# Where the key's norm, the values and the first query group are prepared in a three-layer attention kernel

## Chip, cores and metric

One core of one Trainium2 chip runs the whole program. The metric is the device time of one execution in microseconds, lower is better.

## The reference

The input x is 2 sequences of 512 rows and 128 columns. Four blocks each add their result to x: a mixture of eight experts with two chosen per row, and three layers of causal attention with 16 query heads of 64 columns that share one key and one value head. The first attention layer has no normalised queries or keys and a given bias; the second and third normalise them and get their bias from a small position network. What one of the later attention layers computes, cut to what matters:

```python
xn = ln(x, g_norm)
q = (xn @ Wq).reshape(b, n, HEADS, DIM_HEAD).transpose(0, 2, 1, 3)
kv = xn @ Wkv
k, v = (kv[..., :DIM_HEAD], kv[..., DIM_HEAD:])
q = l2norm(q) * q_scale
k = l2norm(k) * k_scale
sim = jnp.einsum('bhid,bjd->bhij', q, k) * SCALE
sim = jnp.where(causal, neg, sim + attn_bias)
attn = jax.nn.softmax(sim, axis=-1)
out = jnp.einsum('bhij,bjd->bhid', attn, v)
out = out.transpose(0, 2, 1, 3).reshape(b, n, HEADS * DIM_HEAD)
return ln(out @ Wout, g_out)
```

A null key and a null value, the same for all rows, are put ahead of k and v (left out above).

## The kernel before

The 1024 rows are 8 tiles of 128. One tile of one layer is a **step**: layers have steps 0 to 7, step s is tile s // 2 of sequence s % 2, and its scores have width 128 * (s // 2 + 1), so 128, 128, 256, 256, 384, 384, 512, 512. Steps follow one another through the three attention layers, 24 in all. In the code the loop of a layer runs over s = 2 to 9, where 8 and 9 are steps 0 and 1 of the next layer. A step has 16 heads. In the narrow steps (0 to 3) two heads go together, in the wide steps (4 to 7) one at a time.

For each head PE makes the scores (queries times keys, twice: `q_stack` with the rounded part of the split keys, `q_ones` with the low part and the mask), DVE adds the bias and takes the maximum (`logits`), ACT takes the exponential, PE transposes the probabilities three heads later, ACT or DVE copies them, and five heads later PE multiplies them by `values` (`times_values`, four heads at a time, signal `av_ready`). The score banks are two, so the scores of a head wait for the logits of the head before the last one.

Between the heads of step s all engines also prepare the tile m of step s + 1, and finish step s - 1. At which head an engine does which piece stands in the tables `TENSOR_AT_...`, `SCALAR_AT_...` and `VECTOR_AT_...`, one set for wide and one for narrow steps. Each engine works through its own list in order, and waits on semaphores. The pieces that matter here:

- PE: `project_kvn` and `project_q` write keys, values and queries of m to the two `misc` banks. `project_q` of the second half waits for `kvn_sb`. `keys_t` turns the split keys (waits `k_split_ready`), `queries_t` the split queries. `reciprocals_wide` (the operation on `r_b`) waits until both query halves have left their bank. `project_output` needs `null_wt` and `o_t` of step s - 1.
- ACT: `raw_queries` copies half the queries to `q_raw` and squares them into `q_n`.
- DVE: `keys_values` (lines 939 to 946) copies keys and values to `kvn` and sums the key's squares into column 0 of `sumsq`. `query_squares` sums each head's squares; its first half takes the key's column along. `split_keys` (lines 956 to 972) copies `values`, scales the key by `r_norm` and splits it in two parts.
- POOL: `queries` takes the power -0.5 of `sumsq` (the root, line 497), scales and splits the queries, one half after the other. Behind them come `output_rstd`, `input_rstd`, in the first layer's odd steps also `causal` (line 533), then `spread_reciprocals` and four times `queries_ones` (line 519), the copy of a query group that the scores of the next step wait for.

In `split_keys` DVE waits for `norm_ready`, which is the root of the first query half with the key, and for tiles from the ninth on also for `av_ready`: `values` may be overwritten only when the step before the running one has used up the old ones.

```python
if m.c >= STEPS:
    dve.wait_ge(av_ready, m.count(GROUPS, -GROUPS))
dve.tensor_copy(values[:, m.c % BATCH, m.c % STEPS // BATCH, 0:DH], kvn[:, DH:KV])
if m.normalises():
    dve.wait_ge(norm_ready, m.normed(2, 1))
```

## Time and profile before

| what | us |
|---|---|
| median of 3 runs | 698.44 |
| lowest and highest of them | 694.92, 704.04 |
| the profiled execution | 690.07 |
| its span, first to last instruction | 688.3 |

The profile is one execution, 8.4 us under the median. A row of a timeline has the start in us, the duration in us, the engine, the line, the operation, output<-input, the shape and the count; in brackets stands how long the engine stood idle ahead of it and whom it waited for ("issue": for nothing that the profile shows). POOL is GpSimd, DVE VectorE, ACT ScalarE, PE TensorE.

### The profile page before, as it was taken

Reading aid. Unit: us, or ns where it says so; the run is one execution under the profiler, and the core shown is the slowest. Engines: PE = TensorE matmul, PEld = TensorE weight load, DVE = VectorE, ACT = ScalarE, POOL = GpSimd, SP = SyncE. Lnnn points to the kernel's source line nnn. Section 1 sums busy time; section 2 is a strip of 40 time slices with the busy share of each in tenths; the row PEclk is TensorE's granted clock in tenths of the full one; section 3 lists DMA queues with packets and bytes.
Section 4 is the critical chain, followed back from the end, with each engine's and each line's share of the span. In section 5 each row is a group of like instructions: output and inputs, shape, how many; then the busy total and the mean of one; then the engine's idle time right before and its main releaser. Section 6 shows DMA issues by size and latency. Waiting matters only on the chain.

```text
span 688.3 us, 13788 instructions
## 1 busy us (share of the span) xinstructions
PE 620.7 (90%) x4190; PEld 463.0 (67%) x4190; DVE 518.7 (75%) x1767; ACT 466.3 (68%) x1321; POOL 314.9 (46%) x372
## 2 busy tenths in 40 slices
PE   7987966998999999889889999999888989999996
PEld 3556644776776777657667777777655766777774
DVE  3763568777767768788898887877888888787763
ACT  2535544677777787677668668787667867868762
POOL 4232245335324244675666355453766465456200
PEclk9999987999999999999999999999999999999999
DMA  6800406986984100600000000000000000000000
GB/s 164 251 5 1 123 0 160 173 98 178 199 116 179 67 0 5 242 1 1 1 1 1 1 1 1 2 1 2 1 1 6 5 4 2 4 6 2 5 1 8
DMA packets 26920, 34.82 MB, mean 51 GB/s; under 512 B 4816, under 2 KB 15440, under 8 KB 26848
## 3 DMA queue, kind: packets, MB, share of 16 engines
q1 hardware_dynamic: 21424, 25.01, 11.2%
q10 hardware_dynamic: 5424, 8.93, 10.2%
q8 instruction: 35, 0.57, 0.3%
q14 instruction: 37, 0.30, 0.1%
HBM read 25.03 MB, written 8.91 MB: 49 GB/s over the span
## 4 chain that ended last, share of the span: by engine, by line
PE 62%; DVE 15%; issue 11%; ACT 9%; POOL 1%; DMA 1%; ACTq 1%; DVEq 0%; POOLq 0%
PE bank L1200 49%; PE bank L1384 10%; ACT probs L681 3%; DVE probs L1014 3%; PE bank L1426 1%; ACT q_n L653 1%; ACT probs_t L695 1%; DVE o_t L1051 1%; DVE k_split L970 1%; ACT o_t L672 1%; ACT bias L604 1%; DMA m_b<-in_b_t 1%; DVE xn L936 1%; DVE values L960 1%; ACT q_stack L664 1%
## 5 line engine op out<-in xcount | busy, mean ns | idle before, releaser
L681 ACT ACTIVATE probs<-probs,neg_max 128x128 f32<-128x128 f32 (+3 forms) x384 | 215.2, 563 | 84.1 <-DVE neg_max L1014 82.8
L1014 DVE CUSTOM_DVE_ANT_0 probs<-bank,bias,neg_null 128x128 f32<-128x128 f32 (+3 forms) x384 | 202.5, 547 | 91.6 <-PE bank L1200 86.6
L1200 PE MATMUL bank<-keys,q_stack 128*128 128x128 f32 (+3 forms) x384 | 155.6, 417 | 11.6 <-issue 10.4
L695 ACT COPY probs_t<-bank 128x512 f32<-128x512 f32 (+2 forms) x216 | 110.9, 515 | 75.7 <-PE bank L1384 75.2
L1384 PE MATMUL bank<-ident,probs 128*128 128x128 f32 x960 | 153.6, 275 | 1.3 <-ACT probs_t L695 0.9
L1200 PE MATMUL bank<-probs_t,values 128*64 128x256 f32 x960 | 125.5, 391 | 12.2 <-DVE o_t L1051 9.0
L1384 PEld LDWEIGHTS bank<-ident,probs 128*128 128x128 f32 x960 | 116.9, 140 | 18.9 <-issue 1.7
L1200 PE MATMUL bank<-keys,q_ones 128*128 128x128 f32 (+3 forms) x384 | 120.3, 325 | 0.0
L1200 PEld LDWEIGHTS bank<-keys,q_stack 128*128 128x128 f32 x384 | 74.5, 194 | 40.5 <-issue 37.0
L1200 PEld LDWEIGHTS bank<-probs_t,values 128*64 128x64 f32 x960 | 61.3, 137 | 49.5 <-issue 20.4
L1200 PEld LDWEIGHTS bank<-keys,q_ones 128*128 128x128 f32 x384 | 74.3, 193 | 11.3 <-issue 11.3
L681 ACT ACTIVATION_READ_ACCUMULATOR probs<-probs,neg_max 128x1 f32 x384 | 74.2, 193 | 0.0
L519 POOL CAST q_ones<-q_stack 64x512 fp32r<-64x512 f32 x96 | 56.0, 611 | 37.8 <-ACT q_stack L664 37.8
L487 POOL TENSOR_TENSOR y_rstd<-y_var,rsqrt_power 128x1 f32<-128x1 f32 x24 | 14.2, 593 | 128.1 <-DVE y_var L1063 128.1
L497 POOL TENSOR_TENSOR r_norm<-sumsq,norm_power 128x9 f32<-128x9 f32 (+1 forms) x32 | 55.2, 1725 | 29.4 <-DVE sumsq L953 28.9
L526 POOL COPY r_b<-r_denom 128x512 f32<-128x512 f32 x48 | 29.4, 612 | 84.3 <-DVE null_w L1043 84.3
L1200 PE MATMUL bank<-ident_r,q_split 128*128 128x128 f32 x384 | 54.8, 280 | 4.6 <-ACT q_stack L664 3.4
L1200 PEld LDWEIGHTS bank<-ident_r,q_split 128*128 128x128 f32 x384 | 47.7, 191 | 11.5 <-issue 11.5
L1200 PE MATMUL bank<-w_o,o_t 128*128 128x128 f32 x384 | 49.6, 284 | 5.0 <-DVE null_wt L1055 4.7
L664 ACT CAST q_stack<-bank 128x512 fp32r<-128x512 f32 x96 | 51.1, 582 | 4.3 <-PE bank L1200 4.1
L1200 PE MATMUL bank<-w_q,xn_t 128*128 128x512 f32 x96 | 52.4, 628 | 0.1
L1200 PEld LDWEIGHTS bank<-w_o,o_t 128*128 128x128 f32 x384 | 45.8, 196 | 9.2 <-DVE o_t L1051 5.5
(153 smaller groups left out, 903.7 us busy)
## 6 DMA issues: line engine op xcount, KB each, us to landing
rel_bias<-m_bias ACTq DMA_DIRECT2D x2, 4096.0 KB, 46.2
bias<-rel_bias SPq DMA_DIRECT2D x2, 4096.0 KB, 14.1
bias<-in_attn_bias SPq DMA_DIRECT2D x1, 4096.0 KB, 35.0
bias<-in_attn_bias SPq DMA_DIRECT2D x1, 3072.0 KB, 29.9
bias<-in_attn_bias SPq DMA_DIRECT2D x1, 2048.0 KB, 9.6
bias<-in_attn_bias SPq DMA_DIRECT2D x1, 1024.0 KB, 11.3
w_q<-in_w_q SPq DMA_DIRECT2D x1, 1024.0 KB, 5.5
x_res<-in_x SPq DMA_DIRECT2D x2, 256.0 KB, 5.7
```

Of the source, the lines that this page charges most:

```text
L487: pool.tensor_tensor(y_rstd[:], y_var[:], rsqrt_power[:, 0:1], ALU.pow).then_inc(y_rstd_ready, 1)
L497: pool.tensor_tensor(r_norm[:, a:b], sumsq[:, a:b], power, ALU.pow).then_inc(norm_ready, 1)
L519: pool.tensor_copy(q_ones[0:DH, b, hs, :], q_stack[0:DH, b, hs, :]).then_inc(q_ones_ready, 1)
L526: pool.tensor_copy(r_b[:, hs, :], r_denom[:, hs].unsqueeze(2).to_broadcast([P, HALF, DH])).then_inc(r_spread, 1)
L604: act.activation(m_h[:, i, :], m_h[:, i, :], ACT.Identity, bias=m_shift[:, i:i + 1], scale=m_rstd[:, i:i + 1]).then_inc(m_norm_ready, 1)
L653: act.activation(squares, misc[half][:], ACT.Square).then_inc(q_sq_sb, 1)
L664: act.copy(q_stack[:, b, hs, :].rearrange("p h c -> p (h c)"), misc[g % 2][:]).then_inc(q_ready, 1)
L681: act.activation(probs[:, i % RING, cols], probs[:, i % RING, cols], ACT.Exp, bias=neg_max[:, s % BATCH, h:h + 1], scale=-1.0, accum_out=s ...
L695: act.copy(probs_t[:, i % T_RING, 0:n * w], probs_t_bank[i % 2][:, 0:n * w]).then_inc(copied_scalar, 1)
L1014: dve.tensor_tensor_reduce(probs[:, i % RING, cols], scores_ps[i % 2][:, cols], part[:, h, :], -1.0, neg_null[:, s % BATCH, h:h + 1], ALU. ...
L1200: return pe.matmul(to, stationary, moving, start=start, stop=stop, skip_group_check=True)
L1384: ins = pe.transpose(probs_t_bank[i % 2][:, P * c:P * (c + 1)], probs[:, i % RING, P * c:P * (c + 1)], ident[:])
```

## The change

Five edits go together.

1. The key's root is taken on its own. `keys_values` floors column 0 of `sumsq` and signals `k_sumsq_ready`; POOL's new `key_length` takes its power ahead of the query halves. `query_squares` and the root of the first half have 8 columns instead of 9. `split_keys` waits for `k_norm_ready`.
2. `split_keys` moves from head 10 to head 8 in wide steps and from head 7 to head 5 in narrow ones.
3. The copy to `values` moves from `split_keys` to `keys_values` (head 2 or 3), ahead of the copy to `kvn`. It reads the PSUM bank instead of `kvn`, and the wait for `av_ready` goes with it.
4. ACT squares the queries first and copies them second. There are two signals, `q_sq_sb` for the squares and `q_raw_sb` for the copy, and whoever waited for the bank to come free now waits for `q_raw_sb`.
5. In narrow steps POOL copies the first query group (`queries_ones(m, 0)`) between `output_rstd` and `input_rstd`, and `spread_reciprocals` of the running step goes behind the other three groups.

```diff
 SCALAR_AT_NARROW = dict(input_t=0, raw_queries=(3, 5), r_wide=(6, 7), queries_t=(12, 13, 14, 15))
-VECTOR_AT_WIDE = dict(keys_values=2, normalize=(6, 8), query_squares=(4, 6), split_keys=10, null_weights_t=9, keys_t=10,
+VECTOR_AT_WIDE = dict(keys_values=2, normalize=(6, 8), query_squares=(4, 6), split_keys=8, null_weights_t=9, keys_t=10,
                       output_stats=11, input_stats=12, null_scores=14, add_output=15, input_norm=13)
-VECTOR_AT_NARROW = dict(keys_values=3, normalize=(7, 8), query_squares=(4, 6), split_keys=7, null_weights_t=8, keys_t=10,
+VECTOR_AT_NARROW = dict(keys_values=3, normalize=(7, 8), query_squares=(4, 6), split_keys=5, null_weights_t=8, keys_t=10,
                         output_stats=12, input_stats=13, null_scores=14, add_output=15, input_norm=14)
...
 
-                a, b = (0, 1 + HALF) if half == 0 else (1 + HALF, 1 + HEADS)
                 h0, h1 = half * HALF, (half + 1) * HALF
+                a, b = 1 + h0, 1 + h1
 
                 if m.normalises():
                     pool.wait_ge(sumsq_ready, m.normed(2, half + 1))
                     power = pick(norm_power, m.of_layer())[:, a:b]
                     pool.tensor_tensor(r_norm[:, a:b], sumsq[:, a:b], power, ALU.pow).then_inc(norm_ready, 1)
                     pool.wait_ge(norm_ready, m.normed(2, half + 1))
+                    pool.wait_ge(q_raw_sb, m.count(2, half + 1))
                     pool.tensor_tensor(q_n[:, h0:h1, :], q_raw[:, h0:h1, :],
                                        r_norm[:, 1 + h0:1 + h1].unsqueeze(2).to_broadcast([P, HALF, DH]),
                                        ALU.mult).then_inc(q_scaled, 1)
                     pool.wait_ge(q_scaled, m.normed(2, half + 1))
                 else:
-                    pool.wait_ge(q_sq_sb, m.count(2, half + 1))
+                    pool.wait_ge(q_raw_sb, m.count(2, half + 1))
                 given = q_n if m.normalises() else q_raw
...
 
+            def key_length(m):
+                pool.wait_ge(k_sumsq_ready, m.normed(1, 1))
+                pool.tensor_tensor(r_norm[:, 0:1], sumsq[:, 0:1], norm_power[:, 0, 0:1], ALU.pow
+                                   ).then_inc(k_norm_ready, 1)
+
             def queries_ones(m, g):
...
                 m, after = Step(layer, s + 1), Step(layer, s + 2)
+                pairs = lot(lots_of(s)[0])[1] == 2
                 if s >= 1:
                     spread_reciprocals(Step(layer, s - 1), 1)
                 if m.exists():
+                    if m.normalises():
+                        key_length(m)
                     for half in range(2):
                         queries(m, half)
                 if s >= 1:
                     output_rstd(Step(layer, s - 1))
                 if after.exists():
+                    if pairs:
+                        queries_ones(m, 0)
                     input_rstd(after)
                 if layer == 0 and s % 2 == 1 and s // 2 + 1 < ROWS:
                     causal(s // 2 + 1)
-                spread_reciprocals(Step(layer, s), 0)
+                if not pairs:
+                    spread_reciprocals(Step(layer, s), 0)
                 if m.exists():
-                    for g in range(GROUPS):
+                    for g in range(1 if pairs else 0, GROUPS):
                         queries_ones(m, g)
+                if pairs:
+                    spread_reciprocals(Step(layer, s), 0)
                 if layer == 0 and s == 0:
...
                 if m.normalises():
-                    act.copy(raw, misc[half][:])
                     act.activation(squares, misc[half][:], ACT.Square).then_inc(q_sq_sb, 1)
-                else:
-                    act.copy(raw, misc[half][:]).then_inc(q_sq_sb, 1)
+                act.copy(raw, misc[half][:]).then_inc(q_raw_sb, 1)
 
...
                 dve.wait_ge(kvn_ps, m.count(1, 1))
+                if m.c >= STEPS:
+                    dve.wait_ge(av_ready, m.count(GROUPS, -GROUPS))
+                dve.tensor_copy(values[:, m.c % BATCH, m.c % STEPS // BATCH, 0:DH], misc[1][:, DH:KV])
                 dve.tensor_copy(kvn[:], misc[1][:, 0:PROJ]).then_inc(kvn_sb, 1)
                 dve.wait_ge(kvn_sb, m.count(1, 1))
                 if m.normalises():
                     link(dve.tensor_tensor_reduce(k_sq[:], kvn[:, 0:DH], kvn[:, 0:DH], 1.0, 0.0,
                                                   ALU.mult, ALU.add, sumsq[:, 0:1]))
+                    dve.tensor_scalar(sumsq[:, 0:1], sumsq[:, 0:1], NORM_FLOOR, None, ALU.max
+                                      ).then_inc(k_sumsq_ready, 1)
 
             def query_squares(m, half):
-                a, b = (0, 1 + HALF) if half == 0 else (1 + HALF, 1 + HEADS)
-                dve.wait_ge(q_sq_sb, m.count(2, half + 1))
+                a, b = 1 + half * HALF, 1 + (half + 1) * HALF
+                dve.wait_ge(q_sq_sb, m.normed(2, half + 1))
                 squares = q_n[:, half * HALF:(half + 1) * HALF, :]
-                link(dve.tensor_reduce(sumsq[:, 1 + half * HALF:b], squares, AX_X, ALU.add))
+                link(dve.tensor_reduce(sumsq[:, a:b], squares, AX_X, ALU.add))
                 dve.tensor_scalar(sumsq[:, a:b], sumsq[:, a:b], NORM_FLOOR, None, ALU.max
                                   ).then_inc(sumsq_ready, 1)
 
             def split_keys(m):
 
-                if m.c >= STEPS:
-                    dve.wait_ge(av_ready, m.count(GROUPS, -GROUPS))
-                dve.tensor_copy(values[:, m.c % BATCH, m.c % STEPS // BATCH, 0:DH], kvn[:, DH:KV])
                 if m.normalises():
-                    dve.wait_ge(norm_ready, m.normed(2, 1))
+                    dve.wait_ge(k_norm_ready, m.normed(1, 1))
                     link(dve.scalar_tensor_tensor(out=k_n[:], in0=kvn[:, 0:DH], scalar=r_norm[:, 0:1],
...
                 if Step(n.layer, n.c + 2).exists():
-                    pe.wait_ge(q_sq_sb, Step(n.layer, n.c + 2).count(2, half + 1))
+                    pe.wait_ge(q_raw_sb, Step(n.layer, n.c + 2).count(2, half + 1))
```

The other waits for `q_sq_sb` on PE become waits for `q_raw_sb` in the same way.

DVE in the last step of the first attention layer (wide, head 2): `kvn` holds the projected keys and values, `k_sq` the key's squares, and the ISA rows with `probs` are logits. Before:

```order
L1023 COPY probs_t<-bank 128x512 [waits av_ready,probs_t_ready]
L942 COPY kvn<-bank 128x144 [waits kvn_ps]
L945 ISA k_sq,sumsq<-kvn 128x64 [waits kvn_sb]
L945 ISA sumsq 128x1
L1014 ISA probs,neg_max<-bank,bias,neg_null 128x512 [waits probs_t_ready,scores_ready,vector_link]
L1014 ISA neg_max 128x1
L1038 TENSOR_TENSOR denom<-sums,null_p 128x8 [waits null_p_ready,probs_ready]
```

and now:

```order
L1038 COPY probs_t<-bank 128x512 [waits av_ready,probs_t_ready]
L957 COPY values<-bank 128x64 [waits av_ready,kvn_ps]
L958 COPY kvn<-bank 128x144
L961 ISA k_sq,sumsq<-kvn 128x64 [waits kvn_sb]
L961 ISA sumsq 128x1
L963 TENSOR_SCALAR sumsq<-sumsq 128x1 [waits vector_link]
L1029 ISA probs,neg_max<-bank,bias,neg_null 128x512 [waits probs_t_ready,scores_ready]
L1029 ISA neg_max 128x1
```

The copy to `values` stands ahead of that to `kvn`, with the wait for `av_ready`, and the logits of head 3 stand behind it.

DVE in step 3 of the second attention layer, heads 6 and 7 before (`o_t` is the output of the step before, being scaled; `k_n` the scaled key):

```order
L1014 ISA probs,neg_max<-bank,bias,neg_null 128x256
L1014 ISA neg_max 128x1
L952 TENSOR_REDUCE sumsq<-q_n 128x8 [waits q_sq_sb]
L953 TENSOR_SCALAR sumsq<-sumsq 128x8 [waits vector_link]
L1030 TENSOR_TENSOR null_arg<-neg_null,neg_max 128x8 [waits logits_ready]
L1051 TENSOR_TENSOR o_t<-bank,o_t 128x512 [waits av_ready,r_wide_sb]
L960 COPY values<-kvn 128x64
L963 SCALAR_TENSOR_TENSOR k_n<-kvn,r_norm,k_factor 128x64 [waits norm_ready]
L970 CAST k_split<-k_n 128x128 [waits k_t_ps,vector_link]
L971 TENSOR_TENSOR k_split<-k_n,k_split 128x64 [waits vector_link]
L1014 ISA probs,neg_max<-bank,bias,neg_null 128x256 [waits probs_t_ready,scores_ready]
```

and the same stretch now, from head 5 on:

```order
L970 TENSOR_REDUCE sumsq<-q_n 128x8 [waits q_sq_sb]
L971 TENSOR_SCALAR sumsq<-sumsq 128x8 [waits vector_link]
L978 SCALAR_TENSOR_TENSOR k_n<-kvn,r_norm,k_factor 128x64 [waits k_norm_ready]
L985 CAST k_split<-k_n 128x128 [waits k_t_ps,vector_link]
L986 TENSOR_TENSOR k_split<-k_n,k_split 128x64 [waits vector_link]
L1029 ISA probs,neg_max<-bank,bias,neg_null 128x256 [waits probs_t_ready,scores_ready]
L1029 ISA neg_max 128x1
L1029 ISA probs,neg_max<-bank,bias,neg_null 128x256
L1029 ISA neg_max 128x1
L970 TENSOR_REDUCE sumsq<-q_n 128x8 [waits q_sq_sb]
L971 TENSOR_SCALAR sumsq<-sumsq 128x8 [waits vector_link]
```

The three instructions of the key have moved ahead of the logits of heads 6 and 7 and wait for the key's own root; `values` is gone from here.

POOL in step 1 of the first attention layer, from the root of the output's variance on (`bias` with AFFINE_SELECT is `causal`). Before:

```order
L487 TENSOR_TENSOR y_rstd<-y_var,rsqrt_power 128x1 [waits y_var_ready]
L456 TENSOR_TENSOR rstd<-var_eps,rsqrt_power 128x1 [waits var_ready]
L533 AFFINE_SELECT bias<-bias 128x16x128 [waits bias_in1]
L526 COPY r_b<-r_denom 128x512 [waits r_wide_ps,r_ready]
L519 COPY q_ones<-q_stack 64x512 [waits q_ready] x4
L477 TENSOR_TENSOR q_n<-w_q,null_kl 128x1024 [waits tables_made,late_in,null_kl_made]
L526 COPY r_b<-r_denom 128x512 [waits r_wide_ps,r_ready]
```

and now:

```order
L488 TENSOR_TENSOR y_rstd<-y_var,rsqrt_power 128x1 [waits y_var_ready]
L526 COPY q_ones<-q_stack 64x512 [waits q_ready]
L457 TENSOR_TENSOR rstd<-var_eps,rsqrt_power 128x1 [waits var_ready]
L540 AFFINE_SELECT bias<-bias 128x16x128 [waits bias_in1]
L526 COPY q_ones<-q_stack 64x512 [waits q_ready] x3
L533 COPY r_b<-r_denom 128x512 [waits r_wide_ps,r_ready]
L478 TENSOR_TENSOR q_n<-w_q,null_kl 128x1024 [waits tables_made,late_in,null_kl_made]
L533 COPY r_b<-r_denom 128x512 [waits r_wide_ps,r_ready]
```

One of the four group copies has moved ahead of `rstd` and of `causal`, and `r_b` behind the other three.

## Rows read from the trace of the kernel before

**Rows 1.** The page: busy time by engine.

```profile
PE 620.7 (90%) x4190; PEld 463.0 (67%) x4190; DVE 518.7 (75%) x1767; ACT 466.3 (68%) x1321; POOL 314.9 (46%) x372
```

**Rows 2.** Stretches: us, busy PE, PEld, DVE, ACT, POOL (instructions), PEclk, DMA share, GB/s.

```profile
298.00:320.00 22.00, 18.38 (x116) 13.94 (x116) 19.25 (x71) 14.14 (x52) 13.93 (x16) 0.92 0.01 2
...
418.00:448.00 30.00, 30.00 (x208) 22.53 (x209) 23.31 (x72) 24.19 (x61) 14.69 (x18) 1.00 0.01 2
```

**Rows 3.** Who waited for whom on PE, whole run: us in total, times, longest.

```profile
PE bank L1200 <- issue: 11.0, 14, 2.8
...
PE bank L1200 <- DVE k_split L971: 4.8, 9, 0.8
```

**Rows 4.** Timeline of PE, step 3 of the second attention layer and its end.

```profile
352.74 0.44 PE L1200 MATMUL bank<-ident_r,k_split 128*128 128x128 f32 x2 [0.45 <-DVE k_split L971]
...
354.43 2.02 PE L1200 MATMUL bank<-w_o,o_t 128*128 128x128 f32 x16 [0.28 <-DVE null_wt L1055]
...
362.24 0.41 PE L1200 MATMUL bank<-keys,q_stack 128*128 128x384 f32 x1 [0.39 <-issue]
```

**Rows 5.** Timeline of POOL, the same step.

```profile
350.77 1.32 POOL L512 TENSOR_TENSOR q_split<-q_n,q_split 128x512 fp32r<-128x512 f32 x1
...
359.49 0.60 POOL L487 TENSOR_TENSOR y_rstd<-y_var,rsqrt_power 128x1 f32<-128x1 f32 x1 [2.62 <-DVE y_var L1063]
360.48 0.55 POOL L456 TENSOR_TENSOR rstd<-var_eps,rsqrt_power 128x1 f32<-128x1 f32 x1 [0.39 <-DVE var_eps L930]
...
361.54 1.17 POOL L519 CAST q_ones<-q_stack 64x512 fp32r<-64x512 f32 x2
```

**Rows 6.** Timeline of PE, where steps 1 and 2 of the first attention layer meet.

```profile
111.80 0.36 PE L1200 MATMUL bank<-keys,q_stack 128*128 128x256 f32 x1 [2.78 <-issue]
```

**Rows 7.** Timeline of DVE, step 3 of the second attention layer.

```profile
344.38 0.30 DVE L942 COPY kvn<-bank 128x144 f32<-128x144 f32 x1
...
347.58 0.48 DVE L1014 CUSTOM_DVE_ANT_0 probs<-bank,bias,neg_null 128x256 f32<-128x256 f32 x1 [0.62 <-PE bank L1200]
...
350.87 1.30 DVE L963 SCALAR_TENSOR_TENSOR k_n<-kvn,r_norm,k_factor 128x64 f32<-128x64 f32 x1
...
352.61 0.48 DVE L1014 CUSTOM_DVE_ANT_0 probs<-bank,bias,neg_null 128x256 f32<-128x256 f32 x1
```

**Rows 8.** Timeline of PE, step 4 of the second attention layer.

```profile
380.69 0.44 PE L1200 MATMUL bank<-ident_r,k_split 128*128 128x128 f32 x2 [0.60 <-DVE k_split L971]
```

**Rows 9.** Timeline of DVE, step 7 of the first attention layer.

```profile
248.31 0.30 DVE L942 COPY kvn<-bank 128x144 f32<-128x144 f32 x1
...
248.91 0.75 DVE L1014 CUSTOM_DVE_ANT_0 probs<-bank,bias,neg_null 128x512 f32<-128x512 f32 x1
```

**Rows 10.** Timeline of PE, the same step.

```profile
250.27 1.95 PE L1200 MATMUL bank<-probs_t,values 128*64 128x256 f32 x16
252.15 0.50 PE L1200 MATMUL bank<-keys,q_stack 128*128 128x512 f32 x1
...
256.26 0.63 PE L1426 MATMUL bank<-ident,r_b 128*128 128x128 f32 x4
```

**Rows 11.** Timeline of ACT, the same step.

```profile
253.83 0.72 ACT L681 ACTIVATE probs<-probs,neg_max 128x512 f32<-128x512 f32 x1
...
255.01 0.59 ACT L652 COPY q_raw<-bank 128x512 f32<-128x512 f32 x1
```

**Rows 12.** Timeline of PE, steps 0 and 1 of the second attention layer, their head 4.

```profile
279.32 1.95 PE L1200 MATMUL bank<-probs_t,values 128*64 128x256 f32 x16
...
300.27 0.65 PE L1200 MATMUL bank<-probs_t,values 128*64 128x256 f32 x4
```

**Rows 13.** Timeline of PE, step 1 of the second attention layer, later on.

```profile
307.28 0.44 PE L1200 MATMUL bank<-ident_r,k_split 128*128 128x128 f32 x2 [0.81 <-DVE k_split L971]
...
308.70 3.19 PE L1200 MATMUL bank<-w_o,o_t 128*128 128x128 f32 x16
```

**Rows 14.** Timeline of DVE, where steps 1 and 2 of the first attention layer meet.

```profile
111.09 4.75 DVE L1070 SCALAR_TENSOR_TENSOR x_res<-y_c,y_rstd,x_res 128x128 f32<-128x128 f32 x1
```

More of the change, by code:

```diff
@@ L1336, in keys_t @@
                 if before is None:
-                    pe.wait_ge(q_sq_sb, m.count(2, 2))
+                    pe.wait_ge(q_raw_sb, m.count(2, 2))
                 else:
@@ L1351, in queries_t @@
                 elif before is None:
[L1352 removed]
+                    pe.wait_ge(q_raw_sb, m.count(2, 1))
                     if m.c == 1:
```

8 lines of the change are left out of this document (4 added, 4 removed).

## The prediction

> **What bounds the kernel now.** I read the page first: PE is busy nine tenths of the span [rows 1]. Then the stretches. In a step of width 512 PE is busy 30.00 of 30 us; in the stretch of width 128 at 298 us it is busy 18.38 of 22 us, at a granted clock of 0.92 [rows 2]. So a wide step is bound by PE's own work, and a delay elsewhere costs something there only if PE comes to wait too. A narrow step is bound by chains that cross engines. Then PE's waits: 4.8 us in 9 waits for the split keys, and 11.0 us in 14 waits on "issue", for which the profile names nobody [rows 3]. In the timelines the latter stand at the first scores of a step: 0.39 us ahead of those at 362.24, while the first `q_ones` copies of POOL ran from 361.54 on [rows 4, 5], and 2.78 us at 111.80, where POOL had `causal` in front of that copy [rows 6]. They are waits for `q_ones`.
>
> The change takes away waits of both kinds. It also adds one wait of DVE, and that is where I looked longest.
>
> **Narrow steps of width 256 in the second and third layer (4 steps).** The scaling of the key took 1.30 us on DVE, from 350.87 to 352.17, because POOL's `q_split` ran from 350.77 to 352.09, and the next logits began at 352.61 [rows 5, 7]. PE waited 0.45 us for the split keys and 0.28 us for `null_wt` behind them [rows 4]. Now the key's three instructions come at head 5, after the sum of the first half's squares. They wait for the key's root; the nearest row is POOL's root of one column, 0.55 us [rows 5], and it can start when `keys_values` is through, more than 1 us ahead. DVE stood idle 0.62 us ahead of the logits of heads 6 and 7 [rows 7], which covers most of the 0.7 us of the three instructions. So 0.45 + 0.28 = 0.7 us a step are gained. The copy to `values` costs between nothing and the 0.30 us of `kvn` [rows 7], a larger copy from the same bank; I take 0.2 us, all of it beside PE's projection. If that cover went, a step would lose up to those 0.3 us again.
>
> The first group's copy now stands right behind `y_rstd` (359.49 + 0.60), not at 361.54 [rows 5], so it ends some 1.4 us earlier and PE's 0.39 us go [rows 4]. But the projection of the keys soon after needs `xn_t` from ACT, whose chain does not start from the scores, so I count half, 0.2 us. Together 0.9 us a step, **-3.6 us** for four.
>
> **Step 4 of both layers.** The split keys come at head 8, not 10, and PE's wait of 0.60 us for them goes [rows 8]: **-1.2 us** for two.
>
> **The moved wait (steps 7, 0 and 1, six places).** `keys_values` now waits for `av_ready` in the loop's steps 7, 8 and 9. The `times_values` that raises it is the last group of the step before, and PE issues it at head 4, while DVE asks for it at head 2 (wide) or 3 (narrow). DVE works in order, so the logits of the next heads stand behind the wait, the sums of squares too, and behind the logits ACT's exponentials.
>
> Step 7: DVE had its copy at 248.31 [rows 9]. PE's `times_values` starts at 250.27 and takes 1.95, so it ends at 252.22 [rows 10]: DVE is held 3.9 us. Behind that come `values` (0.2), `kvn` (0.30), the square and the floor (0.4, my estimate) and the logits of head 3 (0.75) [rows 9], which end near 253.85. PE's next scores, at 252.15, need those logits: +1.7 us. ACT is behind as well: before, it had the exponential at 253.83 and the copy of the second query half at 255.01, and PE took `r_b` at 256.26 [rows 10, 11]. Now ACT has from 253.85 on ten pieces to do in order (three exponentials, two copies of probabilities, one of `o_t`, four on queries), at 0.5 to 0.7 us, the row of a query piece being 0.59 [rows 11]: about 5.8 us, so until 259.65, which is +3.4 us at `r_b`. The bounds are 1.7 and 3.4; I take 3.0, nearer to ACT's end, since ACT has no way around its order. **+6.0 us** for two.
>
> Steps 0 and 1: the `times_values` ends at 279.32 + 1.95 = 281.27 and at 300.27 + 0.65 = 300.92 [rows 12]. By the same reckoning DVE is held 2.9 and 1.8 us, and the second query half reaches ACT, and PE behind it, 1.1 us later in both. Of this the waits that vanish give back most in step 1, which had 0.81 us for the split keys [rows 13], and little in step 0, which had none: +0.7 and +0.2 us, the bounds 0 and 1.5 for each. **+1.8 us** for two layers.
>
> **The first layer.** In step 0 `rstd` and the roots of the null key come one group copy later on POOL (1.17 / 2 = 0.58 us [rows 5]), and DVE waits for them: +0.6. In step 1 PE's wait of 2.78 us goes [rows 6], but DVE's `x_res` ran from 111.09 to 115.84 [rows 14], and none of the next step's logits came before its end. It ended with POOL's unbroken row of copies and products; that row begins a little earlier now: -0.6. Steps 2 and 3 have waits of the same two kinds, and DVE's chain behind `causal` stays where it is; between 0 and 2.78 us for the two I take -1.2. Sum **-1.2 us**.
>
> By the Trainium skill (SBUF — State Buffer, Who interferes with whom) the port pair that VectorE and GpSimd share is locked for one whole instruction, and the other engine blocks until that one ends. Rows 5 and 7 agree (the key's scaling ended 0.08 us after `q_split`); the 4.75 us of `x_res` in rows 14 do not, as five of POOL's instructions passed. If the rule held there after the change, step 1 would be over 3 us shorter, as in rival 2.
>
> **Edits at nothing.** Squares before the copy: PE waited for both before and does now, and nothing else is longer. The key's own root: POOL is busy 14.69 of 30 us in a wide step [rows 2], and if it had no room, its 0.55 us would delay the query halves, which PE takes at head 12 and later.
>
> **Sum.** -3.6 - 1.2 + 6.0 + 1.8 - 1.2 = +1.8 us, on the profiled execution's 690.07: 691.9. That execution lies 8.4 us under the median of 698.44; I carry the offset: **700.2 us**. About 2% (14 us) either way is what a measurement of this kernel can tell from no change.
>
> **Rivals.**
>
> 1. *The new holds also let PE's clock fall.* At 298 us the granted clock was 0.92, behind two waits of PE. Where it had fallen, the 16 matmuls on `w_o` took 3.19 us instead of 2.02 [rows 2, 4, 13]: 1.17 us. A fall twice as long costs 2.3. Six places at 2.3 are 13.8 us, with the sum +15.6: 714 us, slower. It passes 2% from 2.0 us a place on. Against it: at 1.17 a place it is 709, and in the steps of width 256 a wait of 0.45 us did not bring it down.
>    The Trainium skill (TensorE: Matmul & The Clock Gate, Part 1) says that the array's clock follows how busy the engine has lately been and that gaps between bursts bring it down. By that rule the new gaps are dearer than their length.
> 2. *The holds are half hidden and step 1 opens up.* Step 7 at its lower bound (3.4 for two), the `q_ones` gain whole (1.1 a step, -4.5 for four), `x_res` in step 1 through after one copy (-3.6 instead of -0.6): -4.5 - 1.2 + 3.4 + 1.8 - 4.2 = -4.7, so 693.7 us. For it: PE and not ACT bounds wide steps [rows 2]. Against it: ACT's order.
> 3. *The change does not do what it says*: the waits that go come back on `o_t` or `xn_t`, which the same heads wait for. Then only the costs stay, 6.0 + 1.8 = 7.8: 706.2 us.
>
> **Chances.** The forecast (696 to 704) 0.54, rival 1 0.12, rival 2 0.20, rival 3 0.14. Rival 1 is over 2% slower in two thirds of its cases, 0.08. Rival 2 would be over 2% faster only with more than its price, in a fifth of its cases: 0.04. Within 2% the rest, 0.88. The range goes from 691, a little under rival 2, to 709, over rival 3 and the mild form of rival 1.
>
> **What would show it.** In the profile after: PE's waits for the split keys gone, and "issue" at the first scores of narrow steps gone; in step 7 a gap of DVE ahead of `values` of nearly 4 us, a PE wait of 1.7 us at the scores of head 5 and another at `r_b`; DVE held 2.9 and 1.8 us in steps 0 and 1, and nowhere in steps 2 and 3. The prediction is wrong if step 7 is no longer than before, if the steps of width 256 are not 0.9 us shorter, or if PE's clock falls behind the new gaps.

## The result, and the profile after

The changed kernel takes 724.33 us (median of 4 runs, 719.96 to 726.75). The kernel before, run beside it, takes 697.2 us (694.92 to 704.04). The ratio is 1.041, 95% interval [1.036, 1.045]: slower by 4%, or 27 us. The forecast was 700.2 us with the range 691 to 709, so the result lies 15 us above its upper end.

The page of the changed kernel, its span and its busy time by engine, against [rows 1]:

```profile
span 722.5 us, 13858 instructions
PE 632.5 (88%) x4190; PEld 473.3 (66%) x4190; DVE 519.4 (72%) x1783; ACT 466.3 (65%) x1321; POOL 321.0 (44%) x388
```

The span grew by 722.5 - 688.3 = 34.2 us. (The profiled execution of before was one of its quickest, that of after lies on its median, so the profiles differ by more than the medians.) PE has the same 4190 matmuls and is busy 11.8 us longer; the other 22.4 us it stands idle. Its mean granted clock went from 0.979 to 0.955. Who waited for whom on PE (us in total, times, longest), against [rows 3]:

```profile
PE bank L1215 <- DVE null_wt L1070: 23.5, 11, 3.1
PE bank L1215 <- DVE o_t L1066: 12.9, 10, 1.5
...
PE bank L1215 <- DVE neg_max L1029: 5.0, 3, 1.8
...
PE bank L1215 <- issue: 1.7, 3, 1.3
```

Both waits that the change aimed at have gone: those for the split keys in the attention steps entirely, those on "issue" from 11.0 us to 1.7. But the first row is new in size. Before, it read:

```profile
PE bank L1200 <- DVE null_wt L1055: 4.7, 11, 1.3
```

The long ones stand in every wide step of the last two layers that still prepares a tile, and in the last step of the first. Here is step 5 of the second layer, PE at head 10 (the 16 matmuls on `w_o` are `project_output`):

```profile
415.58 0.52 PE L1399 MATMUL bank<-ident,probs 128*128 128x128 f32 x3
419.18 3.48 PE L1215 MATMUL bank<-w_o,o_t 128*128 128x128 f32 x16 [3.08 <-DVE null_wt L1070]
```

DVE in the same 4 us, with the key's three instructions at head 8:

```profile
415.10 0.69 DVE L1066 TENSOR_TENSOR o_t<-bank,o_t 128x512 f32<-128x512 f32 x1 [0.47 <-ACT o_t L685]
415.70 0.55 DVE L978 SCALAR_TENSOR_TENSOR k_n<-kvn,r_norm,k_factor 128x64 f32<-128x64 f32 x1
416.29 0.67 DVE L985 CAST k_split<-k_n 128x128 fp32r<-128x128 f32 x1
416.99 1.31 DVE L986 TENSOR_TENSOR k_split<-k_n,k_split 128x64 fp32r<-128x64 f32 x1
418.23 0.60 DVE L1029 CUSTOM_DVE_ANT_0 probs<-bank,bias,neg_null 128x384 f32<-128x384 f32 x1
...
418.76 0.27 DVE L1070 COPY null_wt<-bank 16x128 f32<-16x128 f32 x1
```

And POOL, on the second half of the queries:

```profile
415.12 1.05 POOL L501 TENSOR_TENSOR q_n<-q_raw,r_norm 128x512 f32<-128x512 f32 x1
416.26 0.62 POOL L511 TENSOR_SCALAR q_split<-q_n 128x512 fp32r<-128x512 f32 x1
416.96 1.26 POOL L514 TENSOR_TENSOR q_split<-q_n,q_split 128x512 fp32r<-128x512 f32 x1
```

Read the ends. `k_n` ends at 416.25 and POOL's `q_n` at 416.17; the cast ends at 416.96 and POOL's first `q_split` at 416.88; the last one ends at 418.30 and POOL's second `q_split` at 418.22. Each small instruction of DVE, with input and output in SBUF, is held until the one of POOL beside it ends. The three take 2.53 us (415.70 to 418.23). Behind them come the logits of head 9 and only then `null_wt`, and PE needs `null_wt` before it may go on.

All of this could have been read from the trace of before, from rows of its step 5 that the prediction does not use. POOL:

```profile
403.90 1.05 POOL L499 TENSOR_TENSOR q_n<-q_raw,r_norm 128x512 f32<-128x512 f32 x1
405.04 0.62 POOL L509 TENSOR_SCALAR q_split<-q_n 128x512 fp32r<-128x512 f32 x1
405.74 1.27 POOL L512 TENSOR_TENSOR q_split<-q_n,q_split 128x512 fp32r<-128x512 f32 x1
```

DVE and PE:

```profile
403.87 0.69 DVE L1051 TENSOR_TENSOR o_t<-bank,o_t 128x512 f32<-128x512 f32 x1 [0.47 <-ACT o_t L672]
...
405.01 0.27 DVE L1055 COPY null_wt<-bank 16x128 f32<-16x128 f32 x1
```

```profile
405.43 2.02 PE L1200 MATMUL bank<-w_o,o_t 128*128 128x128 f32 x16 [0.55 <-DVE null_wt L1055]
```

The new place of the key's instructions is right behind that `o_t`, at 404.48. Three instructions put there meet POOL's three and end with the last of them, at 407.01: 2.53 us, the very figure that came. And PE already waited 0.55 us for `null_wt`, so nothing covers them: 0.55 + 2.53 = 3.08, the wait of the trace after.

The clock makes it dearer. The stretch from the `w_o` in step 4 to that in step 5 as windows (us, busy PE, PEld, DVE, ACT, POOL, PEclk, DMA share, GB/s), second and third layer, before:

```profile
377.65:405.43 27.78, 25.93 (x181) 19.74 (x181) 22.59 (x73) 20.28 (x58) 14.96 (x18) 1.00 0.01 2
...
579.07:606.84 27.77, 25.83 (x181) 19.72 (x181) 22.62 (x73) 20.38 (x58) 14.95 (x18) 1.00 0.01 4
```

and after:

```profile
389.90:419.20 29.30, 25.77 (x181) 19.74 (x181) 22.96 (x74) 20.42 (x58) 14.34 (x17) 0.99 0.00 1
...
604.48:637.27 32.79, 29.61 (x180) 23.00 (x181) 22.84 (x74) 20.59 (x58) 14.33 (x17) 0.86 0.01 3
```

The same stretch with the same waits takes 29.3 us where the clock stays and 32.8 where it falls: PE's busy time is 3.84 us longer for the same work. Behind the eight waits of 2 to 3 us the 16 matmuls on `w_o` took 3.48 to 3.75 us at four places and 2.73 at one; at three they kept their 2.02. So the clock fell behind some of these waits and not behind others.

The hold that the prediction priced came as forecast. Step 7 of the first layer, DVE and PE, against [rows 9, 10]:

```profile
256.08 0.22 DVE L957 COPY values<-bank 128x64 f32<-128x64 f32 x1 [3.94 <-PE bank L1215]
256.22 0.30 DVE L958 COPY kvn<-bank 128x144 f32<-128x144 f32 x1
```

```profile
257.75 0.50 PE L1215 MATMUL bank<-keys,q_stack 128*128 128x512 f32 x1 [1.79 <-DVE neg_max L1029]
...
259.65 0.63 PE L1441 MATMUL bank<-ident,r_b 128*128 128x128 f32 x4 [0.72 <-ACT q_raw L668]
...
263.48 0.63 PE L1441 MATMUL bank<-ident,r_b 128*128 128x128 f32 x4 [0.55 <-ACT q_raw L668]
```

DVE is held 3.94 us (forecast 3.9), PE waits 1.79 at the scores (1.7), then twice more for the queries' copy on ACT.

### The profile page after: what moved, and what is told of

It is laid out like the page before. It is cut to its first block, busy times and chain, and to the rows that moved or that the text cites. A ratio compares the mean times of both kernels' runs of the same rounds, so it can differ in the third digit from the quotient of the medians.

```text
span 722.5 us, 13858 instructions
## 1 busy us (share of the span) xinstructions
PE 632.5 (88%) x4190; PEld 473.3 (66%) x4190; DVE 519.4 (72%) x1783; ACT 466.3 (65%) x1321; POOL 321.0 (44%) x388
## 4 chain that ended last, share of the span: by engine, by line
PE 56%; DVE 17%; issue 13%; ACT 10%; POOL 1%; DMA 1%; SPq 1%; DVEq 0%; POOLq 0%; ACTq 0%
PE bank L1215 45%; PE bank L1399 9%; DVE probs L1029 4%; ACT probs L694 4%; DVE o_t L1066 2%; ACT q_stack L677 1%; ACT probs_t L708 1%; ACT o_t L685 1%; DVE sumsq L970 1%; DVE probs_t L1038 1%; DVE denom L1053 1%; PE bank L1441 1%; DVE k_split L985 1%; DMA bias<-in_sw_up 1%; DVE k_n L978 1%
## 5 line engine op out<-in xcount | busy, mean ns | idle before, releaser
L1215 PE MATMUL bank<-keys,q_stack 128*128 128x128 f32 (+3 forms) x384 | 158.1, 423 | 6.1 <-DVE neg_max L1029 5.0
L1399 PE MATMUL bank<-ident,probs 128*128 128x128 f32 x960 | 156.0, 278 | 1.3 <-ACT probs_t L708 0.6
L1215 PE MATMUL bank<-probs_t,values 128*64 128x256 f32 x960 | 127.0, 394 | 15.4 <-DVE o_t L1066 12.9
L1399 PEld LDWEIGHTS bank<-ident,probs 128*128 128x128 f32 x960 | 118.4, 142 | 19.8 <-issue 2.8
L1215 PE MATMUL bank<-keys,q_ones 128*128 128x128 f32 (+3 forms) x384 | 122.1, 329 | 0.0
L1215 PEld LDWEIGHTS bank<-keys,q_stack 128*128 128x128 f32 x384 | 76.1, 198 | 34.4 <-issue 24.0
L1215 PEld LDWEIGHTS bank<-keys,q_ones 128*128 128x128 f32 x384 | 75.9, 198 | 11.6 <-issue 11.6
L1215 PE MATMUL bank<-w_o,o_t 128*128 128x128 f32 x384 | 56.5, 309 | 23.5 <-DVE null_wt L1070 23.5
L1215 PEld LDWEIGHTS bank<-w_o,o_t 128*128 128x128 f32 x384 | 53.4, 223 | 25.8 <-issue 24.3
L533 POOL COPY r_b<-r_denom 128x512 f32<-128x512 f32 x48 | 29.3, 609 | 86.6 <-DVE null_w L1058 86.6
L498 POOL TENSOR_TENSOR r_norm<-sumsq,norm_power 128x8 f32<-128x8 f32 x32 | 52.9, 1652 | 14.2 <-DVE sumsq L971 13.5
```

What stands on the lines that cost most here:

```text
L498: pool.tensor_tensor(r_norm[:, a:b], sumsq[:, a:b], power, ALU.pow).then_inc(norm_ready, 1)
L533: pool.tensor_copy(r_b[:, hs, :], r_denom[:, hs].unsqueeze(2).to_broadcast([P, HALF, DH])).then_inc(r_spread, 1)
L1215: return pe.matmul(to, stationary, moving, start=start, stop=stop, skip_group_check=True)
L1399: ins = pe.transpose(probs_t_bank[i % 2][:, P * c:P * (c + 1)], probs[:, i % RING, P * c:P * (c + 1)], ident[:])
```

## The experiments

The theories. **A**: the wide split keys at head 8 cost most, because they stand ahead of `null_wt` and because POOL's work on the second query half stretches them. **B**: the moved wait for `av_ready` costs most, and the rest follows from it. **C**: the smaller edits (values from PSUM, squares first, own root) cost a little everywhere. All times are medians. The versions ran in four groups, `e1` to `e4`, `e5` to `e8`, `e9` to `e12` and the last two, each on another chip; the kernel before, run with each group, had 697.3, 701.2, 703.5 and 696.1 us, and single runs of it lie between 691 and 706. So two versions a few us apart are told apart by their traces rather than by the medians. Where a step is given in us, it runs from the `w_o` in the step before it to its own `w_o`.

### The two large parts, undone and done alone

`e1_wide10`, one number undone:

```diff
-VECTOR_AT_WIDE = dict(keys_values=2, normalize=(6, 8), query_squares=(4, 6), split_keys=8, null_weights_t=9, keys_t=10,
+VECTOR_AT_WIDE = dict(keys_values=2, normalize=(6, 8), query_squares=(4, 6), split_keys=10, null_weights_t=9, keys_t=10,
```

> The changed kernel with one number undone: in wide steps the split keys stand at head 10 again, behind null_wt of head 9. Theory A (at head 8 the key's three instructions stand ahead of null_wt while GpSimd scales and splits the second query half; each is held until one of GpSimd's instructions ends, null_wt comes late, and PE waits 2 to 3 us ahead of w_o, then runs at a fallen clock): PE's wait for null_wt falls from 23.5 us to about 5 us, and the time by 20 to 26 us, from 724 to 698 to 704 us. Theory B (the moved wait for av_ready, with the values' copy at head 2 or 3, is what costs, and the waits for null_wt follow from it): less than 6 us fall. Theory C (reading values from PSUM, the squares ahead of the copies or the key's own root costs a little in every step): less than 10 us fall, and the wide steps that do not end in the hold stay longer than before.

Measured: 691.65 us, ratio to before 0.994 [0.991, 0.997]. That is 32.7 us less than the changed kernel, more than theory A asked. PE's waits for `null_wt` fell to 3.5 us and its busy time to 621.3: 20.0 + 11.2 = 31.2 us, against 30.2 us of span.

`e2_values`, the other part undone:

```diff
-                if m.c >= STEPS:
-                    dve.wait_ge(av_ready, m.count(GROUPS, -GROUPS))
-                dve.tensor_copy(values[:, m.c % BATCH, m.c % STEPS // BATCH, 0:DH], misc[1][:, DH:KV])
                 dve.tensor_copy(kvn[:], misc[1][:, 0:PROJ]).then_inc(kvn_sb, 1)
...
             def split_keys(m):
 
+                if m.c >= STEPS:
+                    dve.wait_ge(av_ready, m.count(GROUPS, -GROUPS))
+                dve.tensor_copy(values[:, m.c % BATCH, m.c % STEPS // BATCH, 0:DH], kvn[:, DH:KV])
```

> The changed kernel with the copy to values and its wait for av_ready back in split_keys, read from kvn, while the split keys stay at heads 8 and 5. Theory A: only the hold of steps 7, 0 and 1 goes, worth some 3 us in step 7 and 0.5 us in the others for each of two layers, and one more small copy of 0.2 us stands at head 8: 5 to 9 us less, 715 to 719 us, with PE's waits for null_wt still over 18 us. Theory B: at least 18 us less, under 706 us.

Measured: 715.76 us, 1.027 [1.024, 1.030], in the interval of theory A; PE still waits 24.0 us for `null_wt`. B has fallen.

`e3_both` is both edits together.

> The changed kernel with both undone: wide split keys at head 10, values copied in split_keys behind the wait for av_ready. What is left are the key's own root, the split keys of narrow steps at head 5, squares ahead of the copies and the first query group's copy between the roots. Theory A with the hold at its price: 692 to 696 us, some 3 us below the kernel before, as the narrow steps keep their gain of about 1 us and more each. Theory C: 700 us or more, slower than the kernel before.

Measured: 681.16 us (679.83 to 692.08), 0.976 [0.972, 0.980], 11 us below what theory A asked. The rest of the change is worth more than I had given it: about 16 us between medians, 8 between the profiled spans (688.3 and 680.3). C has fallen as well.

`e4_before8` is the kernel before with `split_keys=8` in its wide table.

> The kernel before with one number changed: in wide steps the split keys (with the values' copy and its wait) stand at head 8 instead of 10. Theory A: this alone costs nearly all, 18 to 26 us more, 715 to 723 us, with PE waiting 2 to 3 us for null_wt in most wide steps. Theory B: within 5 us of the kernel before, since no hold is added. If it costs something between, the order on DVE costs only together with the queries' own timing that the squares and the separate root bring.

Measured: 729.86 us (724.17 to 734.47), 1.047 [1.038, 1.056], above theory A's interval too. The one number costs 32.6 us by itself, with the copy to `values` and its wait moved along. Its DVE at head 8 of step 5 of the second layer, with the copy to `values` as a fourth:

```profile
426.43 0.52 DVE L960 COPY values<-kvn 128x64 f32<-128x64 f32 x1
426.87 0.27 DVE L963 SCALAR_TENSOR_TENSOR k_n<-kvn,r_norm,k_factor 128x64 f32<-128x64 f32 x1
427.17 0.52 DVE L970 CAST k_split<-k_n 128x128 fp32r<-128x128 f32 x1
427.73 1.31 DVE L971 TENSOR_TENSOR k_split<-k_n,k_split 128x64 fp32r<-128x64 f32 x1
```

The next logits begin at 428.96. Four instructions or three, they take the same 2.53 us: what counts is when POOL is through (its last `q_split` here ends at 428.96).

### The place, or the company of POOL?

`e5_wide9` is `e3_both` with `split_keys=9` in wide steps, where the code puts it behind `null_wt`.

> The version with values in split_keys and the wide split keys at head 10 (681.2 us), with the split keys at head 9 instead: there they stand directly behind null_wt and its logits. Theory A1 (what costs at head 8 is that null_wt, which PE's w_o needs, stands behind the key's instructions): 679 to 685 us, PE waits for null_wt no longer than 0.6 us in the wide steps. Theory A2 (what costs is that DVE is held at all while GpSimd works on the second query half, whatever stands behind it; the hold at head 9 is as long as at head 8): 695 us or more, with PE waiting for the logits of heads 10 and 11 instead.

Measured: 686.18 us (679.79 to 693.34), 0.983 [0.967, 0.999]; the median lies between the two expectations, the trace decides. (The trace is of the run of 693.34 us.) DVE in that step 5:

```profile
406.40 0.27 DVE L1070 COPY null_wt<-bank 16x128 f32<-16x128 f32 x1
406.60 0.52 DVE L975 COPY values<-kvn 128x64 f32<-128x64 f32 x1
407.04 0.27 DVE L978 SCALAR_TENSOR_TENSOR k_n<-kvn,r_norm,k_factor 128x64 f32<-128x64 f32 x1
407.34 1.18 DVE L985 CAST k_split<-k_n 128x128 fp32r<-128x128 f32 x1
408.56 0.22 DVE L986 TENSOR_TENSOR k_split<-k_n,k_split 128x64 fp32r<-128x64 f32 x1
408.70 0.61 DVE L1029 CUSTOM_DVE_ANT_0 probs<-bank,bias,neg_null 128x384 f32<-128x384 f32 x1
```

The stretch is 2.10 us, hardly shorter, but it stands behind `null_wt`, and PE's waits for `null_wt` are 3.5 us in 5 as in `e3_both`. Its wide steps are as long as there (26.65 against 26.63 us from the `w_o` in step 4 to that in step 5). So a stretched piece costs nothing where nobody waits behind it.

`e6_poolwait` and `e14_after_poolwait` keep head 8 and take POOL away, the first in `e2_values`, the second in the changed kernel itself:

```diff
                     pool.wait_ge(q_raw_sb, m.count(2, half + 1))
+                    if half == 1 and lot(lots_of(m.c - 1)[0])[1] == 1:
+                        pool.wait_ge(k_split_ready, m.count(1, 1))
                     pool.tensor_tensor(q_n[:, h0:h1, :], q_raw[:, h0:h1, :],
```

> The version with values in split_keys and the split keys at heads 8 and 5 (715.8 us), with one wait more on GpSimd: in wide steps the scaling of the second query half waits until the key's split is through. The order on DVE is the same, head 8 ahead of null_wt, but GpSimd is silent while DVE does it. If GpSimd's instructions hold DVE's: the four instructions of DVE take about 0.9 us in the wide steps and not 2.5 us, PE's waits for null_wt fall from 2.2 to 3.1 us to 0.5 to 1.5 us each, and the time falls by 10 to 25 us, to 691 to 706 us. If it is only that three or four instructions more stand ahead of null_wt: no fall, 714 us or more, and later queries on top.

Measured: 690.25 us, 0.995 [0.991, 0.999]: 25.5 us less than `e2_values`, a little more than expected.

> The changed kernel as it is with one wait more on GpSimd: in wide steps the scaling of the second query half waits for the key's split. If GpSimd's work on the second half is what makes the key's instructions at head 8 dear here too, DVE's three take some 0.7 us instead of 2.5, PE's waits for null_wt fall from 23.5 us to 6 to 12 us, and the time from 724 us to 697 to 706 us (25.5 us less in the version without the hold). If in the changed kernel the hold of step 7 and the waits it sends on play a part in the waits for null_wt of the other wide steps: 710 us or more.

Measured: 698.66 us (696.1 to 701.81, 10 runs), 1.006 [1.003, 1.009]: 25.7 us less than the changed kernel. The same step 5, DVE, then PE:

```profile
405.81 0.28 DVE L980 SCALAR_TENSOR_TENSOR k_n<-kvn,r_norm,k_factor 128x64 f32<-128x64 f32 x1
406.12 0.23 DVE L987 CAST k_split<-k_n 128x128 fp32r<-128x128 f32 x1
406.38 0.23 DVE L988 TENSOR_TENSOR k_split<-k_n,k_split 128x64 fp32r<-128x64 f32 x1
406.52 0.61 DVE L1031 CUSTOM_DVE_ANT_0 probs<-bank,bias,neg_null 128x384 f32<-128x384 f32 x1
```

```profile
407.48 2.02 PE L1217 MATMUL bank<-w_o,o_t 128*128 128x128 f32 x16 [1.27 <-DVE null_wt L1072]
```

The same three instructions in the same place take 0.71 us instead of 2.53, the wait falls from 3.08 to 1.27, and `w_o` runs at full clock. Over the whole run PE's waits for `null_wt` fall from 23.5 to 9.8 us and its busy time from 632.5 to 617.3: 13.7 + 15.2 = 28.9, against 28.1 us of span. So of the 34.6 us between `e2_values` and `e3_both`, 25.5 are POOL's company. The other 9.1 are left when POOL waits: the mere place makes up most of them, as by the traces the eight wide steps concerned are 0.8 to 0.9 us longer each in `e6_poolwait` than in `e3_both`. And about half of what POOL's company costs comes through the clock.

### The hold

`e9_two_values` is `e1_wide10` with a second place for the first tile of `values` in every other layer, so that the wait asks for products long done:

```diff
-        values = sb("values", [P, BATCH, ROWS, DH])
+        values = sb("values", [P, BATCH, ROWS + 1, DH])
...
-                    dve.wait_ge(av_ready, m.count(GROUPS, -GROUPS))
+                    dve.wait_ge(av_ready, m.count(GROUPS, -2 * GROUPS))
```

> The changed kernel with wide split keys at head 10 (691.7 us), where the copy to values still stands in keys_values and reads PSUM, but the first tile of values has a second place for every other layer, so that DVE's wait for av_ready asks only for products that are long done. Theory H (the price of that placement is the hold of DVE in steps 7, 0 and 1): 679 to 683 us, as the version with the copy in split_keys (681.2 us), and DVE's copy to values in step 7 follows its predecessor without a gap. Theory P (reading values from PSUM or one more copy ahead of kvn is what costs): 688 us or more.

Measured: 681.27 us, 0.970 [0.964, 0.976]: 10.4 us less than `e1_wide10`, as theory H had it. The copy stands directly behind its predecessor:

```profile
247.73 0.69 DVE L1043 COPY probs_t<-bank 128x512 f32<-128x512 f32 x1
248.33 0.22 DVE L962 COPY values<-bank 128x64 f32<-128x64 f32 x1
```

### The smaller edits

`e7_ones_late` puts POOL's first group copy and `spread_reciprocals` back to their old places in `e3_both`.

> The 681.2 us version with the first query group's copy back behind input_rstd and spread_reciprocals, as in the kernel before. The prediction priced this edit at 0.2 us a narrow step and 0.6 us in the first layer, 2 us in all: 682 to 684 us. If the waits on issue (11.0 us in 14 before) went whole because of it: 687 to 692 us.

Measured: 686.90 us (683.95 to 690.99), 0.987 [0.976, 0.998]: 5.7 us more between medians, between the two expectations.

`e10_ones_alone` makes only this edit in the kernel before.

> The kernel before with only the order on GpSimd changed: in narrow steps the first query group's copy between the roots, spread_reciprocals of the running step behind the other three. The prediction's price is about 2 us in all: 695 us against 697 to 701 us of the kernel before, profiled 688. If it carries most of the gain of the 681 us version (whose removal of it cost 5.7 us): 5 to 8 us less than the kernel before, profiled 680 to 684.

Measured: 691.91 us, 0.983 [0.977, 0.989] beside a kernel before of 703.5; but the profiled span is 688.3 us, exactly that of before. PE's waits on "issue" fell from 11.0 to 0.6 us, and those for `null_wt` grew from 4.7 to 5.8 us. Its size stays open between nothing and 12 us.

`e11_narrow7` puts the narrow split keys back in `e3_both`:

```diff
-VECTOR_AT_NARROW = dict(keys_values=3, normalize=(7, 8), query_squares=(4, 6), split_keys=5, null_weights_t=8, keys_t=10,
+VECTOR_AT_NARROW = dict(keys_values=3, normalize=(7, 8), query_squares=(4, 6), split_keys=7, null_weights_t=8, keys_t=10,
```

> The 681.2 us version with the split keys of narrow steps at head 7 again (the key's own root stays). If moving them ahead is what takes away PE's waits for the split keys in narrow steps (4.8 us in 9, with null_wt behind them): 3 to 6 us more, 684 to 687 us. If the key's own root alone did it: 680 to 682 us, no PE wait for k_split longer than 0.2 us.

Measured: 693.63 us (691.31 to 694.49), 0.986 [0.981, 0.991]: 12.5 us more than `e3_both`, over twice the upper expectation. Steps 0 and 1 of the last two layers are 1.0 to 1.6 us longer each, 4.8 us in all, and PE waits for the split keys again (3.0 us in 6 times, the longest 1.0). The larger part is the clock: in step 2 of the first layer and of the third the granted clock was 0.82 and 0.72, against 0.87 and 0.85, and these steps took 2.5 and 3.3 us more.

`e8_copy_first` has ScalarE copy before it squares, with one signal, in `e3_both`:

```diff
                 if m.normalises():
-                    act.activation(squares, misc[half][:], ACT.Square).then_inc(q_sq_sb, 1)
-                act.copy(raw, misc[half][:]).then_inc(q_raw_sb, 1)
+                    act.copy(raw, misc[half][:])
+                    act.activation(squares, misc[half][:], ACT.Square).then_inc(q_raw_sb, 1)
+                else:
+                    act.copy(raw, misc[half][:]).then_inc(q_raw_sb, 1)
```

> The 681.2 us version with ScalarE's copy of the queries ahead of their squares again, one signal for both. The prediction priced this at nothing: 680 to 683 us. If the earlier squares are what brings the sums of squares and with them DVE's next logits forward in every step: 686 us or more.

Measured: 677.65 us (676.16 to 681.70), 0.973 [0.961, 0.984]: 3.5 us less between medians, with ranges that overlap. In the second and third layer, the stretch from the `w_o` in step 1 to that in step 2 took 19.7 us in both, where `e3_both` had 21.9 and 23.5; steps 4 and 5 became 0.5 us longer each. The first of these is mostly the clock. The stretch in `e8_copy_first`:

```profile
308.62:328.35 19.73, 17.72 (x130) 13.73 (x129) 17.66 (x72) 15.54 (x51) 15.54 (x18) 1.00 0.00 1
```

and in `e3_both`, both layers:

```profile
306.93:328.82 21.89, 19.05 (x130) 14.72 (x129) 18.81 (x72) 15.76 (x51) 14.94 (x18) 0.92 0.01 1
503.32:526.81 23.49, 20.68 (x130) 16.33 (x129) 18.51 (x72) 15.94 (x51) 14.94 (x18) 0.85 0.02 5
```

The same 130 entries of PE take 17.72, 19.05 or 20.68 us at a granted clock of 1.00, 0.92 and 0.85. But ScalarE's order is not what it takes. The changed kernel, which squares first, has the same step 2 of the second layer at full clock:

```profile
322.10:341.81 19.71, 17.69 (x130) 13.72 (x129) 17.54 (x72) 15.53 (x51) 15.49 (x18) 1.00 0.01 1
```

With copies first, all four such steps of `e8_copy_first` and `e12_mixed` kept the clock, but in the trace of `e13_best`, of its run of 692.65 us, both were at 0.85. What keeps it up stays open.

`e12_mixed` takes copies first in narrow and squares first in wide steps, `e13_best` adds the second place of `e9_two_values`.

> The 681.2 us version with ScalarE's order by kind of step: squares ahead of the copies in wide steps, copies ahead of squares in narrow ones. With copies first everywhere (677.7 us) the step from tile 1 to tile 2 of the second and third layer was 2.2 to 3.8 us shorter, and each wide step with normalised tiles about 0.5 us longer. If the two effects are independent: 674 to 677 us, the fastest so far. If they are not: between 677 and 682 us.

Measured: 676.33 us (674.67 to 680.32), 0.963 [0.957, 0.968]: the lowest median of all, 3.7% below the kernel before, with PE busy 617.1 us.

> The 676.3 us version (ScalarE's order by kind of step) with the copy to values in keys_values from PSUM and the second place for the first tile of values, so without the hold. If the copy from PSUM, which GpSimd does not hold, is worth something where the copy from kvn took up to 0.84 us at head 10: 672 to 676 us. If DVE at head 2 or 3 has less room than at head 10: 677 to 680 us.

Measured: 676.74 us (674.87 to 692.65), 0.968 [0.960, 0.977]. It lies between the two expectations: once its wait is gone, the moved copy of the values is worth nothing measurable.

## Why the prediction was wrong

**The step that failed** is "Step 4 of both layers": "The split keys come at head 8, not 10, and PE's wait of 0.60 us for them goes: -1.2 us for two." I asked only who waits for the split keys, never who stands behind them on DVE. I also counted two steps, where the table moves the piece in all the wide steps; since PE did not wait for the split keys in the others, I took them as untouched. The move alone costs 32.6 us (`e4_before8`), and undoing it brings 32.7 (`e1_wide10`). Measured one after the other, the parts of the change are +32.7 us for the wide move, +10.5 for the moved copy and its wait (`e1_wide10` against `e3_both`) and -16.0 for the rest, together the +27.

The move did not even buy the 0.60 us. In `e1_wide10` and `e3_both`, with the split keys at head 10, PE waits for them in no attention step: the other edits had removed that wait, though no run shows which of them. In the trace of before it was itself the company of POOL, whose second `q_split` ended at 380.29:

```profile
379.20 1.18 DVE L970 CAST k_split<-k_n 128x128 fp32r<-128x128 f32 x1
```

The text had both halves of the mechanism in its hands: it prices a stretched `k_n` at 1.30 us beside `q_split` in a narrow step, and says under the moved wait that DVE works in order. It applied neither to head 8.

By the Trainium skill (SBUF — State Buffer, Who interferes with whom) DVE and GpSimd share one pair of ports to SBUF, and whoever holds it blocks the other for the whole instruction. The ends in step 5 agree, to 0.08 us, three times over. My prediction worked out a time from that rule for `x_res` alone, where it asked for a gain.

**The hold** was the right mechanism. DVE's gaps came as 3.94, 2.51 and 1.80 us (forecast 3.9, 2.9 and 1.8). The terms 6.0 + 1.8 = 7.8 us are net of the waits that vanish in the same steps, so they compare with `e1_wide10` against the kernel before: step 7 is 3.4 us longer in both layers (forecast 3.0), step 0 by 0.4 and 1.6 (0.7), step 1 by 0.4 and 0.8 (0.2), 9.9 us in all. The hold itself costs 10.4 us between medians (`e9_two_values` against `e1_wide10`; 8.6 by `e2_values` against the changed kernel). What I had not followed is the products of the later head groups in steps 0 and 1: PE waits 1.51 and 1.50 us for `o_t` there.

**The narrow steps.** For steps 2 and 3 the forecast was 0.9 us each. Step 3 became 0.7 to 0.8 us shorter in the changed kernel and in `e3_both`, in both layers. Step 2 is 3.3 and 1.1 us shorter in the changed kernel; in `e3_both` it is 1.1 shorter in one layer and 1.3 longer in the other, where the clock was 0.85. Under-sized were steps 0 and 1: there I set only the vanished waits, 0.81 us in step 1, against the hold, but without the hold (`e3_both`) these steps are 1.0 to 2.1 us shorter than before, 6.2 us in the two layers. The narrow move as a whole is worth 12.5 us by `e11_narrow7`, 5.8 of them in the two steps where the clock fell. The group copy between the roots, 2 us in the forecast, measured 5.7 between medians, with an interval that does not settle it; in the trace of `e7_ones_late` steps 1 and 4 of the last two layers are 0.8 and 0.9 us longer than in `e3_both`, at a granted clock of 1.00 in both.

**The first layer**, -1.2 us: from the `w_o` for step 0 to that for step 3 it is 74.1 us before, 72.1 in `e3_both` and 72.9 in `e14_after_poolwait`, so a gain of 1.2 to 2.0. In the changed kernel it is 76.4, of which the stretch before the last `w_o` has a granted clock of 0.94 where `e14_after_poolwait` has 1.00, and 1.6 us more. The wait of 2.78 us on "issue" did go, and DVE was held on the next piece instead, as I had feared for `x_res`: PE waited 5.15 us for `xn` there.

**Squares before the copy**, priced at nothing: copies first are 3.5 us quicker between medians, which the overlapping ranges do not settle.

**Rival 1** named the clock and slower, at 714 us, but behind the holds. In `e1_wide10`, which has the holds without the wide move, the clock did fall, to 0.90 to 0.92 in steps 1 and 2 of the last two layers; but PE is busy only 4.3 us longer than in `e9_two_values`, which lacks the holds (621.3 and 617.0), and no 2% are lost. The falls that cost came behind `null_wt`. It had the second half of the mechanism and the wrong wait. Its mild form is also summed wrongly: at 1.17 us a place the six places give 7.0, so 707 us and not 709. The offset of 8.4 us was carried from one execution's place among its runs. The profiled execution of after lies on its median, so here it said nothing of the next kernel.

What stays open: what decides whether the clock falls, behind the waits of 2 to 3 us and in the narrow steps 1 and 2. In the latter it is worth 2 to 4 us a layer and differs among versions that differ in one small edit, and with it the size of the two smallest edits' gains, the group copy's and ScalarE's order.

## What to carry to other kernels

When a piece is moved up on an in-order engine, look at its new place and not at the wait that it is to remove: take the start of what now stands behind it and ask whether somebody already waits for that; here a row with a wait of 0.55 us said that every us put ahead would be paid in full. Then lay the other engine's rows for the same microseconds beside it: here small DVE instructions with operands in SBUF took as long as POOL's instructions beside them, 2.53 us for three of them and for four. And check whether the wait that the move aims at is still there without it; here it was gone. And count a table's edit in every step that the table serves, not only in those where the old wait stood.

## What the hardware showed

A held DVE instruction is not always let in at the end of one POOL instruction. Where steps 1 and 2 of the first layer meet, in the changed kernel, DVE, then POOL:

```profile
109.68 6.56 DVE L949 TENSOR_SCALAR xn<-x_res,mv,rstd 128x128 f32<-128x128 f32 x1 [0.18 <-POOL rstd L457]
```

```profile
109.61 2.01 POOL L540 TENSOR_SCALAR_AFFINE_SELECT bias<-bias 128x2048 f32<-128x2048 f32 x1
111.57 1.72 POOL L526 CAST q_ones<-q_stack 64x512 fp32r<-64x512 f32 x3
113.24 0.61 POOL L533 COPY r_b<-r_denom 128x512 f32<-128x512 f32 x1
113.82 2.33 POOL L478 TENSOR_TENSOR q_n<-w_q,null_kl 128x1024 f32<-128x1024 f32 x1
```

An instruction that takes 0.34 us at its quickest in the same trace took 6.56 and ended with the last of six POOL instructions (116.15), as `x_res` did in [rows 14]. POOL's six follow one another without a gap: each begins before the end of the one ahead. In step 5 the three of POOL, which wait for each other, have gaps of 0.08 to 0.09 us between them, and there DVE got in each time. The rows fit one reading, that DVE gets in at POOL's next gap and not at its next instruction; no run here tests it by itself. By the Trainium skill (SBUF — State Buffer, Who interferes with whom) the pair is held for one whole instruction; taken as the length of the block, that would have ended `xn` at 111.6, and the trace has 116.24.

The second surprise is the clock's share: of 28.9 us that PE lost to POOL's company, 15.2 were longer matmuls, at a mean granted clock of 0.955 against 0.978, and 13.7 waiting.
